# Expert rows added to the residual in DRAM by accumulating indirect stores

### What does this kernel compute?

```python
x = x + _L0_xattn_ref(_layernorm(x), ctx_512, ctx_512)
x = x + _L0_ffn_ref(_layernorm(x), router_w, gate_w, up_w, down_w)
x = x + _L1_xattn_ref(_layernorm(x), ctx_512, Wq, w_kc_q, w_kc_kv, W_qr, W_kr, Wo)
x = x + _L1_ffn_ref(_layernorm(x), weight, scale, expert_masks, router_w)

def _L0_ffn_ref(x, ...):                       # cut
    probs = softmax(x @ router_w.T)
    top_w, top_i = top_k(probs, 2)             # two experts of eight for each row
    top_w = top_w / sum(top_w)
    combine = sum(top_w[..., None] * one_hot(top_i, 8))
    for e in range(8):
        a = bitlinear(x, up_w[e]) * square(relu(bitlinear(x, gate_w[e])))
        out = out + combine[:, e:e + 1] * bitlinear(a, down_w[e])
    return out
```

### What does the change do?

`y_rows` and the sixteen gathers that bring it back are gone. `X` is copied to a new DRAM tensor `x_sums` of 4096 rows once the first attention has ended: once to its first 1024 rows, which hold the residual, and three more times to the 3072 spare rows. Each row's gates and experts are stored beside it in `x_rows`, so GpSimd forms the gates of a block from its gathered rows, and VectorE multiplies them into the block's output scale. Each block's output is then added to `x_sums` by an accumulating indirect store, to the row that the output belongs to, or to a spare row where the block has no row at that place. Each store waits for the one before it. After the 24th, `X` is loaded back by four plain loads. The normalised rows of tiles 4 to 7 are computed on ScalarE. Keys are turned after the first attention, and the first folds of weights are made in the last expert blocks, in other PSUM banks. ScalarE's loop over blocks is unrolled.

```diff
-            for par in range(2):
-                sp.sem_inc(y_stored[par], 16)
-            with sp.Fori(0, NBLK // 2) as i:
-                for par in range(2):
-                    sp.wait_ge(y_copied, 2 * i + par + 2)
-                    sp.dma_start(y_rows[bass.ds((2 * i + par) * P, P), :], y[par][:]).then_inc(y_stored[par], 16)
+            def begin_sums(n):
+                sp.dma_start(x_sums.rearrange("(n t p) d -> n p t d", t=NT, p=P)[n], X[:]).then_inc(sums_begun, 16)
+
+            sp.wait_ge(x1_ready, NT)
+            begin_sums(0)
             sp.wait_ge(xrow_ready, 1)
             sp.dma_start(x_rows.rearrange("(t p) d -> p t d", p=P), xrow[:].bitcast(U32)).then_inc(xrow_stored, 16)
+            for n in range(1, 1 + NBLK // NT):
+                begin_sums(n)
+
+            sp.wait_ge(y_stored, 16 * NBLK)
+            for c in range(NT // 2):
+                sp.dma_start(X[:, 2 * c:2 * c + 2, :], x_sums[0:NT * P].rearrange("(t p) d -> p t d", p=P)[:, 2 * c:2 * c + 2, :]).then_inc(x_back[c], 16)
...
-            for par in range(2):
-                pool.wait_ge(y_stored[par], 16 * (NBLK // 2) + 16)
-            for t in range(NT):
                 for k in range(2):
-                    c = k * NT + t
-                    pool.indirect_dma_start(out=yg[:, t, k, :], out_offset=None, in_=y_rows,
-                                            in_offset=bass.IndirectOffsetOnAxis(ap=RB.y_index[:, c:c + 1], axis=0)).then_inc(y_back[t], 16)
+                    gates, experts = (xg[j % 4][:, at + 2 * k:at + 2 * k + 2].bitcast(F32) for at in (GATES, EXPERTS))
+                    ins = pool.tensor_scalar(gate_parts[:, k, j:j + 1], experts, block_e[:, j:j + 1], gates, ALU.is_equal, ALU.mult)
+                link(ins)
+                pool.tensor_tensor(block_gate[:, j:j + 1], gate_parts[:, 0, j:j + 1], gate_parts[:, 1, j:j + 1], ALU.add).then_inc(gates_ready, 1)
+
+            def add_rows(b):
+                if b == 0:
+                    pool.wait_ge(slot_ready, 1)
+                    pool.wait_ge(sums_begun, 16 + 16 * (NBLK // NT))
+                else:
+                    pool.wait_ge(y_stored, 16 * b)
+                pool.wait_ge(y_copied, b + 2)
+                pool.indirect_dma_start(out=x_sums, out_offset=bass.IndirectOffsetOnAxis(ap=slot[:, b:b + 1], axis=0),
+                                        in_=y[b % 2][:], in_offset=None, compute_op=ALU.add).then_inc(y_stored, 16)
+
+            for j in range(4):
+                gather(j)
+            for j in range(2):
+                block_gates(j)
+            for j in range(4, NBLK + 8):
+                if j - 2 < NBLK:
+                    block_gates(j - 2)
+                if j < NBLK:
+                    gather(j)
+                if j >= 8:
+                    add_rows(j - 8)
...
+                if j == NBLK - 4:
+                    fold_queries(0, 0, 0, A_BANKS_0)
+                if j == NBLK - 3:
+                    pe.wait_ge(hid_done, NBLK + 1)
+                    fold_values(0, 0, V_BANK_0)
+                if j == NBLK - 2:
+                    fold_keys(0, 0)
...
                 act.wait_ge(y_ready, j + 1)
-                act.wait_ge(y_stored[par], 16 * h + 16)
+                if not isinstance(j, int) or j >= 2:
+                    act.wait_ge(y_stored, 16 * j - 16)
                 act.activation(y[par][:], bank[6][:, 0:H], ACT.Copy, scale=hs[r][:, 5:6]).then_inc(y_copied, 1)
...
+            act.wait_ge(scales_q_ready, 1)
+            for t in range(NT // 2, NT):
+                act.activation(XN[:, t, :], X[:, t, :], ACT.Identity, scale=rstd[:, t:t + 1], bias=less_mean_q[:, t:t + 1]).then_inc(XN_acted, 1)
...
+            dve.wait_ge(valid_summed, 1)
+            dve.wait_ge(bconsts_built, 4)
+            link(dve.tensor_scalar(slot_f[:, 0, :], bank[7][:, 0:NBLK], -1.0, 1.0, ALU.mult, ALU.add))
+            link(dve.tensor_tensor(slot_f[:, 1, :], slot_f[:, 0, :], spare[:], ALU.mult))
+            dve.tensor_tensor(slot[:], slot_f[:, 1, :], bank[5][:, 0:NBLK], ALU.add).then_inc(slot_ready, 1)
...
+                dve.wait_ge(gates_ready, j + 1)
+                dve.tensor_scalar(h[:, 5:6], h[:, 2:3], block_w[:, 1, bass.ds(j, 1)], block_gate[:, bass.ds(j, 1)], ALU.mult, ALU.mult)
...
             for t in range(NT):
-                dve.wait_ge(y_back[t], 32)
-                link(dve.scalar_tensor_tensor(X[:, t, :], yg[:, t, 0, :], gate[:, 0, t:t + 1], X[:, t, :], ALU.mult, ALU.add))
-                dve.scalar_tensor_tensor(X[:, t, :], yg[:, t, 1, :], gate[:, 1, t:t + 1], X[:, t, :],
-                                         ALU.mult, ALU.add).then_inc(x2_ready, 1)
-                dve.wait_ge(x2_ready, t + 1)
-                link(dve.bn_stats(stats[:, t, :], X[:, t, :]))
-            normalise()
+                dve.wait_ge(x_back[t // 2], 16)
+                dve.bn_stats(stats[:, t, :], X[:, t, :]).then_inc(x2_ready, 1)
+            dve.wait_ge(x2_ready, NT)
+            aggregate()
+            dve.scalar_tensor_tensor(less_mean_q[:], mv[:, :, 0], -1.0, rstd[:], ALU.mult, ALU.mult).then_inc(scales_q_ready, 1)
+            for t in range(NT // 2):
+                ins = dve.tensor_scalar(XN[:, t, :], X[:, t, :], mv[:, t, 0:1], rstd[:, t:t + 1], ALU.subtract, ALU.mult)
+            ins.then_inc(XN_ready, 1)
```

More of the change, by code:

```diff
@@ L23 @@
 NBLK = 24
-XROW = 258
+XROW = 266
+GATES, EXPERTS = 258, 262
 QMAX = 127.0
@@ L40 @@
 R_W = 4 * QD + P
+A_BANKS, V_BANK = (4, 5), 2
+A_BANKS_0, V_BANK_0 = (7, 0), 1
 UNITS = [(0, 0), (0, 1), (2, 0), (2, 1), (1, 0), (1, 1)]
@@ L88, in __init__ @@
         self.pos_i = sb(f"pos_i{s}", [P, n], I32)
-        self.y_index = sb(f"y_index{s}", [P, n], U32)
         self.at_row = sb(f"at_row{s}", [P, n, P], BF16)
@@ L137, in build @@
         gate = sb("gate", [P, 2, NT])
+        slot = sb("slot", [P, NBLK], U32)
+        less_mean_q = sb("less_mean_q", [P, NT])
         kvr_place = place[0]
@@ L160, in build @@
         hs = [sb(f"hs{i}", [P, 6]) for i in range(4)]
+        spare = sb("spare", [P, NBLK])
+        gate_parts = sb("gate_parts", [P, 2, NBLK])
+        block_gate = sb("block_gate", [P, NBLK])
+        slot_f = sb("slot_f", [P, 2, NBLK])
         a_place = place[0]
@@ L189, in build @@
         y = [sb(f"y{i}", [P, H]) for i in range(2)]
-        yg = sb("yg", [P, NT, 2, H])
         assert place[0] <= SBUF_END - 2 * 4 * NT * H
@@ L267, in build @@
         x_rows = nc.dram_tensor("x_rows", (NT * P, XROW // 2), U32).ap()
-        y_rows = nc.dram_tensor("y_rows", (NBLK * P, H), F32).ap()
+        x_sums = nc.dram_tensor("x_sums", (NT * P + NBLK * P, H), F32).ap()
         ctx_loaded, cst_loaded, out_stored = sem("ctx_loaded"), sem("cst_loaded"), sem("out_stored")
         x_loaded = [sem(f"x_loaded{i}") for i in range(NT // 2)]
-        kv_loaded = [sem(f"kv_loaded{t}") for t in range(NT)]
+        kv_loaded = [sem(f"kv_loaded{t}") for t in range(4)]
         sel_loaded = sem("sel_loaded")
@@ L296, in build @@
         hid_done, hq_ready, h_turned, hT_ready, y_ready, y_copied = (sem(n) for n in ("hid_done", "hq_ready", "h_turned", "hT_ready", "y_ready", "y_copied"))
-        y_stored = [sem(f"y_stored{i}") for i in range(2)]
-        y_back, x2_ready, XNT_split = [sem(f"y_back{t}") for t in range(NT)], sem("x2_ready"), sem("XNT_split")
+        y_stored, sums_begun, valid_summed, slot_ready, gates_ready = (sem(n) for n in ("y_stored", "sums_begun", "valid_summed", "slot_ready", "gates_ready"))
+        x_back, x2_ready, XNT_split = [sem(f"x_back{c}") for c in range(NT // 2)], sem("x2_ready"), sem("XNT_split")
+        scales_q_ready, XN_acted = sem("scales_q_ready"), sem("XN_acted")
         kv_rotated, kv_turned, kvrT_ready = sem("kv_rotated"), sem("kv_turned"), sem("kvrT_ready")
@@ L348, in positions @@
             link(dve.scalar_tensor_tensor(lo, blk, -float(P), pos, ALU.mult, ALU.add))
-            link(dve.tensor_copy(R.y_index[:], pos))
             link(dve.tensor_tensor(R.of_block[:, 0], blk[:, :, None].to_broadcast([P, n, R.n_blk]),
@@ L382, in sort @@
             mm.then_inc(owner_summed, 1)
+            for c in range(n):
+                mm = pe.matmul(bank[7][:, 0:R.n_blk], R.at_row[:, c, :], R.of_block[:, 0, c, :], start=c == 0, stop=c == n - 1)
+            mm.then_inc(valid_summed, 1)
         def best(dve, link, R):
@@ L404, in load_kv @@
             def load_kv(t):
-                sp.dma_start(kv[:, t, :], kv_in[t]).then_inc(kv_loaded[t], 16)
+                sp.dma_start(kv[:, t, :], kv_in[t]).then_inc(kv_loaded[t % 4], 16)
             def load_expert(e):
@@ L498, in _, with gather @@
             pool.tensor_copy(kvr[:, :, 1, :], kvr[:, :, 0, :]).then_inc(kv_rotated, 1)
+            link(pool.tensor_scalar(spare[:], cst[:, C_IOTA:C_IOTA + NBLK], float(P), cst[:, C_ROW:C_ROW + 1], ALU.mult, ALU.add))
+            pool.tensor_scalar(spare[:], spare[:], float(NT * P), None, ALU.add).then_inc(bconsts_built, 1)
             pool.wait_ge(xrow_stored, 16)
```

(103 more changed lines are left out.)

### What does the profiler show before the change?

The page is one execution under the profiler, slowest core; times in us unless marked ns, Lnnn a source line. Parts: engine busy times, 40 slices in busy tenths (PEclk is TensorE's granted clock), DMA queues, the critical chain, the costliest instruction groups (busy, mean ns, idle before and its releaser), DMA issues.

```text
span 590.9 us, 11169 instructions
## 1 busy us (share of the span) xinstructions
PE 412.6 (70%) x3604; PEld 287.0 (49%) x3611; DVE 386.1 (65%) x939; ACT 231.2 (39%) x479; POOL 108.2 (18%) x91
## 2 busy tenths in 40 slices
PE   2747667413665656218999999899999897227982
PEld 1535455412333334115656757567575686216661
DVE  5999999775989982565676585755857734612441
ACT  3758898312878874000131312313122122413430
POOL 1170000004322201710000002900000840400014
PEclk9978798656889896559999999999999899557997
DMA  8936530511122211360304304020002500250001
GB/s 324 372 134 235 223 109 2 139 36 32 46 55 61 59 36 49 101 170 10 121 3 123 96 27 122 0 69 0 0 1 105 199 1 0 107 178 1 0 9 62
DMA packets 18416, 50.51 MB, mean 85 GB/s; under 512 B 2280, under 2 KB 7536, under 8 KB 17360
## 3 DMA queue, kind: packets, MB, share of 16 engines
q1 hardware_dynamic: 15824, 43.25, 21.3%
q0 software_dynamic: 2560, 6.84, 4.3%
HBM read 43.25 MB, written 6.82 MB: 85 GB/s over the span
## 4 chain that ended last, share of the span: by engine, by line
PE 40%; DVE 37%; issue 10%; DMA 3%; POOL 3%; ACT 3%; DVEq 3%; ACTq 0%; SPq 0%; POOLq 0%
PE bank L779 12%; PE bank L788 5%; PE bank L874 4%; PE bank L794 3%; DVE mx L1213 3%; DVE dg L1593 3%; PE bank L835 3%; DVE hid L1374 3%; DVE hs L1376 3%; DVE hid L1373 3%; DVE raw L1252 2%; POOL yg L512 2%; PE bank L763 2%; PE bank L815 2%; PE bank L825 2%
## 5 line engine op out<-in xcount | busy, mean ns | idle before, releaser
L1419 DVE TENSOR_TENSOR roped<-bank,cst 128x512 f32<-128x512 f32 x96 | 61.8, 686 | 47.9 <-PE bank L779 46.4
L522 POOL TENSOR_TENSOR WE<-WE,wT 128x1536 f32<-128x1536 f32 (+2 forms) x9 | 37.6, 4206 | 188.5 <-DMA WE<-_L_ffn_expert_masks_dram 188.5
L505 POOL DMA_INDIRECT xg<-x_rows,owner_b x24 | 23.2, 965 | 139.8 <-DVE owner_b L360 94.4
L1593 DVE SCALAR_TENSOR_TENSOR dg<-bank,pairs,dg 128x256 f32 x40 | 19.4, 484 | 44.3 <-PE bank L949 27.4
L779 PE MATMUL bank<-XNT_hi,AW_hi 128*128 128x512 f32 x96 | 41.3, 430 | 1.7 <-DVE XNT_lo L1448 1.4
L1097 ACT ACTIVATE prob<-prob 128x512 f32<-128x512 f32 x16 | 10.0, 632 | 76.4 <-DVE prob L1428 76.4
L779 PE MATMUL bank<-XNT_hi,AW_lo 128*128 128x512 f32 x96 | 37.9, 395 | 0.0
L779 PE MATMUL bank<-XNT_lo,AW_hi 128*128 128x512 f32 x96 | 37.8, 393 | 0.0
L704 PE MATMUL bank<-ident,hid_q 128*128 128x128 bf16 x96 | 10.3, 236 | 29.9 <-DVE hid_q L1385 28.3
L788 PE MATMUL bank<-roped,MW 128*64 128x512 f32 x128 | 31.0, 604 | 0.2
L874 PE MATMUL bank<-VW,ctxT 128*128 128x256 f32 x128 | 30.5, 390 | 0.0
(11 more groups left out here) (287 smaller groups left out, 984.3 us busy)
## 6 DMA issues: line engine op xcount, KB each, us to landing
raw<-in_L_ffn_w_dram SPq DMA_DIRECT2D x8, 1536.0 KB, 7.1
f_all<-in_L_xattn_fold_dram SPq DMA_DIRECT2D x8, 768.0 KB, 5.0
kv<-in_keys_values_dram SPq DMA_DIRECT2D x8, 656.0 KB, 8.2
WE<-_L_ffn_expert_masks_dram SPq DMA_DIRECT2D x5, 768.0 KB, 7.9
y_rows<-y SPq DMA_DIRECT2D x24, 128.0 KB
WE<-_L_ffn_expert_masks_dram SPq DMA_DIRECT2D x3, 1024.0 KB, 7.7
dg<-x_sorted SPq DMA_DIRECT2D x2, 1026.0 KB, 7.3
f_rot<-in_L_xattn_rot_dram SPq DMA_DIRECT2D x8, 224.0 KB, 6.8
```

The source lines that it names most:

```text
L505: pool.indirect_dma_start(out=xg[j % 4][:].bitcast(U32), out_offset=None, in_=x_rows, in_offset=bass.IndirectOffsetOnAxis(ap=RB.owner[:, j ...
L522: pool.tensor_tensor(WE[:, lo:hi], WE[:, lo:hi], wT[:, None, :].to_broadcast([P, hi - lo, 2 * H]), ALU.mult).then_inc(WE_ready, 1)
L1419: ins = dve.tensor_tensor(roped[n][:, r, :].rearrange("p (b s) -> p b s", s=S), src, cst[:, None, at:at + S].to_broadcast([P, 8, S]), ALU. ...
L1593: dve.scalar_tensor_tensor(at, bank[4 + r % 4][:, 0:H], mask_d[:, bass.ds(j, 1)], at, ALU.mult, ALU.add).then_inc(z_added, 1)
```

### How fast was the old version?

| | before |
|---|---|
| median of 3 runs (lowest to highest) | 591.5 us (589.18 to 595.46) |
| profiled execution, its own time | 592.73 us |
| its span | 590.9 us |
| TensorE busy | 412.6 us, 70% of the span |
| VectorE busy | 386.1 us, 65% |
| ScalarE busy | 231.2 us, 39% |
| GpSimd busy | 108.2 us, 18% |
| chain that ended last | TensorE 40%, VectorE 37%, issue 10% |

### What was expected?

VectorE was taken to pace the expert blocks, and transfers the tail after them. 17.5 us saved in the tail, less 8 us of longer loop and 1.5 us of copies and slot arithmetic, gave 8 us saved: 583 us, range 568 to 607.

### Faster or slower?

The kernel now needs 0.82% more time.

| | before | after |
|---|---|---|
| median | 589.97 us (32 runs) | 595.74 us (32 runs) |
| ratio to the kernel before | | 1.0082, 95% interval 1.0059 to 1.0104 |
| span of the profiled execution | 590.9 us | 600.6 us |
| last output of a block ends | 230.50 | 248.48 |
| first projection of the second attention starts | 268.17 | 270.89 |

The change made the kernel 0.8% slower.

A forecast was written before the change was run, and what follows sets the result against it.

The forecast's parts named there:

- the old tail: Kernel before, last output to first projection: some 37.5 us with little computed, to be replaced by a tail of about 20.
- the estimate of 3.7 us: Expert loop: a gather's 2.74 us plus reading the destination, with the release, gives 3.7 us a block against 3.35.
- 8 us of lengthened loop: Expert loop: 23 intervals at 3.7 us instead of 3.35 were to add 8 us.
- The load back: New tail: four 256 KB loads of X issued in a row were to end after about 5.5 us.
- the aggregate: New tail: aggregating the statistics was to take 3.1 us.
- half of the normalising: New tail: normalising half of the rows, the other half being on ScalarE, was to take 1.4 us.
- the later start of the loop: Before the loop: initial copies of X beside the first gathers and slot arithmetic were to cost about 1.5 us more.
- The last stores: New tail: the last accumulating stores were to take 6.5 us.
- the last statistics: New tail: the last statistics were to take 0.5 us.
- the way from the normalised rows to the first projection: New tail: the first turned half was to take 3 us.
- The tail from the last output: After the expert loop: the new tail was to be about 20 us, saving 17.5 us.
- the strongest way to a slower kernel: Expert loop: stores 5 us apart, unhidden by two buffers, lose 38 us, about 612 us; slower by over 1% had 0.26.

### Why was the prediction wrong?

**The forecast and the outcome.** The forecast was 583 us, 8 us faster, in a range of 568 to 607. Measured were 595.74 us: inside the range only because the range is wide, and 0.8% slower than before (ratio 1.0082, interval 1.0059 to 1.0104), where 1.4% faster was forecast. A time within 1% had been given a chance of 0.14.

**The main cause.** The accumulating stores run at 4.2 us a block, and the blocks before ran at 3.35. The output buffers are only two, so the blocks slowed down to the stores: from the first output to the last they took 93.65 us where they had taken 76.80. The last store then landed another 7.2 us behind the last output. Together (16.9, 7.2 and 1.1 us by which the first output came later) this ate the 22.4 us by which the stretch from the last landing to the first projection, now 15.3 us, undercuts the old tail of 37.7, and 2.7 us more. With both limits of the stores taken away (half of the rows sent to spare rows, so that a store waited only for the one two blocks before, and gates set to a constant instead of formed on GpSimd) the interval fell to 3.39 us and the kernel, part of its sum left out, took 580.94 us, ratio 0.983.

**The step that failed** is the estimate of 3.7 us for the interval between accumulating stores, worked out from a gather's 2.74 us plus a read of the destination. It measured 4.2 us (96.5 us for 23 intervals). The forecast counted 8 us of lengthened loop; the outputs show 16.9. That difference of 9 us is most of what turned 8 us saved into 2.7 us lost at the first projection.

**Why 4.2: two limits, one behind the other.** The estimate looked at landing alone, and too low: a round trip measured 3.5 to 3.9 us and about 0.27 more to the next issue, 4.06 us in all. It left out that GpSimd must issue the store (1.6 us, not the gather's 0.96), form the gates (about 1.0 us behind the issue) and issue the next gather (1.1 us) in the same interval, 4.26 us on average with the gaps. Removing either limit alone exposes the other. With the gates set to a constant alone the interval stayed at 4.08 us and the kernel took 590.91 us, ratio 1.0001; with each store waiting only for the one two blocks before it, and the gates kept, the intervals under GpSimd's load stayed at 4.25 us, only the last eight fell to 2.98, and the kernel took 585.95 us, ratio 0.9911. Had GpSimd's work alone set the pace, about 581 us were expected of the first of these; had the wait alone, about 575 us of the second. Neither was seen.

**Adding is what makes both limits long.** With stores that write instead of adding, in the same chain, the issue took 1.0 us, the interval was 3.67 us while gates were formed and 2.7 to 2.9 where only landing held it, and the kernel took 578.79 us, ratio 0.9803. So at about the 3.7 us an interval that the forecast had reckoned with, the kernel came out faster, as forecast; stores that add, each waiting for the one before, ran at 4.2 instead. The Trainium skill, on the page "DMA: Bandwidth & Descriptors", section "Anatomy of one DMA — SWDGE (gpsimd) path", gives about 2.0 us plus bytes over 436 GB/s for a transfer issued by GpSimd: an estimate of 2.3 us for 128 KB. The last plain store, 2.40 us from the start of its issue to landing, agrees; the last accumulating one, at 3.49 us, does not.

**Why the stores wait for each other at all.** Each row has two experts, so two blocks add to it. The same page, section "Two DMAs through the same engine are not ordered", says that only a semaphore that has reached its full count orders two transfers. No run here let two stores of the same row be under way together; where a store waited only for the one two blocks before it, odd blocks went to rows that no other block wrote.

**What held.** The load back took 5.4 us (5.5 forecast), the aggregate 3.3 (3.1), half of the normalising 1.3 (1.4), and the later start of the loop 1.1 us (1.5). The last stores took 7.2 us where 6.5 were forecast, the last statistics 1.5 us where 0.5 were, and the way from the normalised rows to the first projection 3.8 us where 3 were. The tail from the last output came to 22.4 us, not 20. The forecast had named, as the strongest way to a slower kernel, a store too slow for two buffers to hide; that is what happened, at 4.2 us an interval instead of the 5 that it named.

**The folds made ahead** bring nothing up to the first projection. Put back behind the loop, they left it where it was (270.73 against 270.89), since they fit into the wait for the last stores and the load. The median was 4.5 us lower even so (591.27 against 595.74 us). In the profiles that goes with a softmax product some 200 us later, which then ran ahead of a GpSimd multiplication instead of behind it; that the folds' place decides this was not shown. Where stores no longer held the loop, the keys' fold delayed the last block: from the first store's issue to the last's it was 80.1 us with the folds among the blocks and 77.4 with them behind.

**What stays open** is the rest behind the first projection. There the median rose by 2 to 3 us more than the 2.7 us. In every profile of the changed kernel and of its variants, TensorE's clock was granted at 0.77 on average over a stretch of 15 us around the fifth pair of heads (381 to 396 in the changed kernel), against 0.89 in the kernel before: a mean over its two levels, 2.4 and 1.2 GHz (granted 1.00 and 0.50). TensorE waits for VectorE just before it falls, in both (1.90 us after, 1.78 before), for a softmax product that took 2.97 us in both. The interval between the weight loads on either side grew from 25.9 to 27.2 us. That would be about half of the rest. Nothing was run to tell why the lower clock lasts longer.

### What carries over to other kernels?

A transfer moved from a tail into a loop is priced by the interval at which it can repeat, and that is the longer of two sums: the time from its issue to its landing and on to the next issue, where each waits for the last, and all the work of the engine that issues it. Work out both before the saving is counted; if they lie close together, taking away one of them gives nearly nothing. An accumulating store is not a gather with a read added: here it took 1.1 us longer to land than a plain indirect store of the same rows, 0.6 of it in GpSimd's issue.

### What did the runs show of the hardware?

- An accumulating indirect store of 128 rows of 1 KB took 1.6 us to issue on GpSimd and 3.5 to 3.9 us from the start of the issue to landing; the same store without adding took 1.0 and, for the last one, 2.4 us.
- Small operations on GpSimd are dear: forming the gate of 128 rows, one number each, in three instructions, added about 1.0 us a block, about as much as issuing a gather of these rows (1.1 us).
- A VectorE product of two operands in SBUF, 0.69 us alone, took 4.97 us when it started 0.08 us behind a GpSimd multiplication of 4.7 us (9.42 us for two), and 0.69 us when it started 0.07 us ahead. The Trainium skill, on the page "SBUF — State Buffer", section "Who interferes with whom", says that a VectorE instruction with two SBUF inputs contends with a GpSimd instruction that reads SBUF; the trace agrees. GpSimd's multiplication starts when the transfer of its masks lands, so which of the two comes first hangs on that landing. In the kernel before, the product was held up as well (4.04 us); that executions of one kernel differ by this was not shown, since each has one profile.
